# First attention: one set of value sums for two units, with value rows padded by zeros

## What was changed

Two units now write one set of sums. A row of the value tile holds three cells of 9: nine zeros, the 8 values and the one, nine zeros. The first unit of a two takes the last two cells as weights, the second the first two, so each matmul of L285 has 18 weight columns in place of 9, half of them zeros, and the sums of both units stand in 18 rows of each strip. Bank 7 is copied, the strips are added and the reciprocal is taken once for two units; the multiplication is still one instruction for a unit. VectorE writes the zeros and the ones, ahead of its other clearing; before, GpSimd wrote the ones. z now comes two units after its own, and zT, zo and the statistics of the first half move back by two units.

```diff
+CELLS = DH0 + 1
+ZC = 2 * UH * CELLS
+ZSTEP = 64
...
-        vaug = [rb(f"a_v{b}", [P, TPB, H0, DH0 + 1]) for b in range(NB)]
+        vaug = [rb(f"a_v{b}", [P, TPB, H0, 3 * CELLS]) for b in range(NB)]
...
-            at(later, PER * (u + 1) + LEAD + PVLAG + (PER if u < len(UNITS) - 2 else 4 if u < len(UNITS) - 1 else 0), "z", u)
+            if u % 2:
+                i = u // 2
+                late = (2 * PER if i < len(UNITS) // 2 - 2 else PER if i < len(UNITS) // 2 - 1 else 0)
+                at(later, PER * (u + 1) + LEAD + PVLAG + late, "z", i)
...
-        over = PER * (FIRST_HALF + 2) + LEAD + PVLAG + 3
+        over = PER * (FIRST_HALF + 4) + LEAD + PVLAG + 3
...
-                pe.wait_ge(a_oT, u)
+                second = bool(u % 2)
+                v = vaug[b][:, :, :, (1 - second) * CELLS:(3 - second) * CELLS]
+                pe.wait_ge(a_oT, u // 2)
...
-                    done = mm(bank[7][row:row + DH0 + 1, cols], vaug[b][:, kt, UNITS[u][0] * UH + hh, :],
-                              probs[t % PROBS][:, cols], start=(k0 == 0 and part == 0),
-                              stop=(k0 == ROUNDS_PV - 1 and part == 1))
+                    done = mm(bank[7][row:row + 2 * CELLS, cols], v[:, kt, UNITS[u][0] * UH + hh, :],
+                              probs[t % PROBS][:, cols], start=(not second and k0 == 0 and part == 0),
+                              stop=(second and k0 == ROUNDS_PV - 1 and part == 1))
...
-                if r == 2 * (ROUNDS_PV - 1) and 0 <= u < len(UNITS):
+                if r == 2 * (ROUNDS_PV - 1) and 0 <= u < len(UNITS) and u % 2:
...
-                    act.copy(oT[u % 2][:, :], bank[7]).then_inc(a_oT, 1)
+                    act.copy(oT[i % 2][:, :], bank[7]).then_inc(a_oT, 1)
...
+            for b in range(NB):
+                for i in (0, 2):
+                    vec.memset(vaug[b][:, :, :, i * CELLS:(i + 1) * CELLS], 0.0)
+                vec.memset(vaug[b][:, :, :, 2 * CELLS - 1:2 * CELLS], 1.0).then_inc(p_ones, 1)
...
-                        vec.tensor_tensor(zz, o[:, :, :, 0:DH0],
-                                          rden[:, :, :].unsqueeze(3).to_broadcast([P, QT, UH, DH0]), ALU.mult).then_inc(a_dve, 1)
+                        for e in range(2):
+                            pair, half = UNITS[2 * use[1] + e]
...
+                            done = vec.tensor_tensor(zz, o[:, :, e * UH:(e + 1) * UH, 0:DH0],
+                                                     rden[:, :, e * UH:(e + 1) * UH].unsqueeze(3).to_broadcast([P, QT, UH, DH0]),
+                                                     ALU.mult)
+                        done.then_inc(a_dve, 1)
...
-                if u == FIRST_HALF + 3:
+                if u == FIRST_HALF + 5:
                     normals(gp, 0)
```

More of the change, by code:

```diff
@@ L50 @@
 SPLIT = STRIPS // UH
-ZC = UH * (DH0 + 1)
+CELLS = DH0 + 1
+ZC = 2 * UH * CELLS
+ZSTEP = 64
 DEPTH = 2
@@ L164, in program @@
         nmax = [rb(f"a_nmax{i}", [P, QT, P], F32R) for i in range(2)]
-        rden = rb("a_rden", [P, QT, UH])
+        rden = rb("a_rden", [P, QT, 2 * UH])
         zT = [rb("a_zT", [P, BANK])]
@@ L373, in tensor_a @@
                         out = open_soon(use)
-                        pe.wait_ge(a_dve, lturn["z", FIRST_HALF] + 1)
+                        pe.wait_ge(a_dve, lturn["z", FIRST_HALF // 2] + 1)
                         for a in range(4):
@@ L383, in tensor_a @@
                         for q in range(QT):
-                            done = mm(out[:, q * STRIP:q * STRIP + ZC], oT[use[1] % 2][:, q * P:(q + 1) * P], sums[:, :], start=True,
+                            done = mm(out[:, q * ZSTEP:q * ZSTEP + ZC], oT[use[1] % 2][:, q * P:(q + 1) * P], sums[:, :], start=True,
                                       stop=True)
@@ L437, in scalar_a @@
                         b, i = use[1:]
-                        dst = vaug[b][:, 4 * i:4 * i + 4, :, 0:DH0].rearrange("p k h d -> p (k h) d")
+                        dst = vaug[b][:, 4 * i:4 * i + 4, :, CELLS:CELLS + DH0].rearrange("p k h d -> p (k h) d")
                         act.copy(dst, out.rearrange("p (k d) -> p k d", d=DH0)).then_inc(a_act, 1)
@@ L447, in scalar_a @@
                 u, r = divmod(slot - LEAD - PVLAG - 1, PER)
-                if r == 2 * (ROUNDS_PV - 1) and 0 <= u < len(UNITS):
+                if r == 2 * (ROUNDS_PV - 1) and 0 <= u < len(UNITS) and u % 2:
+                    i = u // 2
                     ac.wait_ge(a_pv, 2 * PER * (u + 1))
-                    if u >= 2:
-                        ac.wait_ge(a_later, lturn["z", u - 2] + 1)
-                    act.copy(oT[u % 2][:, :], bank[7]).then_inc(a_oT, 1)
+                    if i >= 2:
+                        ac.wait_ge(a_later, lturn["z", i - 2] + 1)
+                    act.copy(oT[i % 2][:, :], bank[7]).then_inc(a_oT, 1)
         def residual_rows(i, out):
@@ L509, in vector_a @@
                     elif use[0] == "z":
-                        pair, half = UNITS[use[1]]
                         b = 0
@@ L513, in vector_a @@
                             dv.wait_ge(a_dve, lturn["z", use[1] - 1] + 1)
-                        o = out[:, 0:QT * STRIP].rearrange("p (t s) -> p t s", s=STRIP)[:, :, 0:ZC]
-                        o = o.rearrange("p t (h c) -> p t h c", h=UH)
+                        o = out[:, 0:QT * ZSTEP].rearrange("p (t s) -> p t s", s=ZSTEP)[:, :, 0:ZC]
+                        o = o.rearrange("p t (e c) -> p t e c", c=CELLS)
                         vec.reciprocal(rden[:, :, :], o[:, :, :, DH0]).then_inc(v_own, dv.up())
                         dv.wait_ge(v_own, dv.steps)
-                        t0 = b * TPB + half * QT
-                        cols = slice(pair * UH * DH0, (pair + 1) * UH * DH0)
-                        zz = xin[:, t0:t0 + QT, cols].rearrange("p t (h d) -> p t h d", d=DH0)
-                        vec.tensor_tensor(zz, o[:, :, :, 0:DH0],
-                                          rden[:, :, :].unsqueeze(3).to_broadcast([P, QT, UH, DH0]), ALU.mult).then_inc(a_dve, 1)
+                        for e in range(2):
+                            pair, half = UNITS[2 * use[1] + e]
+                            t0 = b * TPB + half * QT
+                            cols = slice(pair * UH * DH0, (pair + 1) * UH * DH0)
+                            zz = xin[:, t0:t0 + QT, cols].rearrange("p t (h d) -> p t h d", d=DH0)
+                            done = vec.tensor_tensor(zz, o[:, :, e * UH:(e + 1) * UH, 0:DH0],
+                                                     rden[:, :, e * UH:(e + 1) * UH].unsqueeze(3).to_broadcast([P, QT, UH, DH0]),
+                                                     ALU.mult)
+                        done.then_inc(a_dve, 1)
                     elif use[0] == "zo":
@@ L571, in gpsimd_a @@
             gps.memset(minus_half[:, :], -0.5).then_inc(p_half, 1)
-            for b in range(NB):
-                gps.memset(vaug[b][:, :, :, DH0:DH0 + 1], 1.0).then_inc(p_ones, 1)
             for g in range(1, NP):
@@ L886, in tensor_b @@
                     "down": down_proj}
-            pe.wait_ge(a_oT, len(UNITS))
+            pe.wait_ge(a_oT, len(UNITS) // 2)
             pe.wait_ge(a_dve, A_OVER - 1)
@@ L1151, in gpsimd_b @@
         def gpsimd_b(gp, after):
-            gp.wait_ge(a_oT, len(UNITS))
+            gp.wait_ge(a_oT, len(UNITS) // 2)
             gps.memset(hTa[0][:, 0:1], 0.0).then_inc(b_zero, 1)
@@ L1833, in constants @@
     col = np.arange(ZC)[None, :]
-    sums = (strip // SPLIT == col // (DH0 + 1)) & (cell == col % (DH0 + 1))
+    sums = (strip // SPLIT == col // CELLS % UH) & (cell == col % CELLS + col // (UH * CELLS) * CELLS)
     c["c_aug"] = np.concatenate([aug.reshape(P, 2 * 3), sums.astype(f)], 1)
```

## The program it belongs to

```python
# x: (2, 1024, 128); 16 heads of 8
q = (x @ Wq).reshape(n, s, 16, 8); k = ...; v = ...
attn = softmax(einsum('nqhd,nkhd->nqkh', q, k) / sqrt(8), axis=-2)
z = einsum('nqkh,nkhd->nqhd', attn, v).reshape(n, s, 128)
x = layernorm(x + (x + z @ Wout))
...   # then two layers of local attention with a feed-forward part, a causal attention, a mixture of experts
```

## Baseline

| | |
|---|---|
| time, median of 3 runs | 509.33 us (509.23 to 509.44) |
| the profiled execution, its own time | 505.17 us |
| its span in the trace (slowest core) | 503.4 us |
| TensorE matmul busy | 445.1 us (88%) |
| VectorE busy | 390.1 us (77%) |
| ScalarE busy | 368.2 us (73%) |
| GpSimd busy | 195.9 us (39%) |
| 120 to 140 us: TensorE / VectorE / ScalarE busy | 19.90 / 17.11 / 16.54 us |
| last copy of bank 7 (L452) begins | 226.2 us |

### Profiler output for the unedited kernel

The page is one execution under the profiler, slowest core; times in us unless marked ns, Lnnn a source line. Parts: engine busy times, 40 slices in busy tenths (PEclk is TensorE's granted clock), DMA queues, the critical chain, the costliest instruction groups (busy, mean ns, idle before and its releaser), DMA issues.

```text
span 503.4 us, 10859 instructions; the slowest of 8 cores (498.7 to 503.4 us)
## 1 busy us (share of the span) xinstructions
PE 445.1 (88%) x4036; PEld 276.0 (55%) x4036; DVE 390.1 (77%) x773; ACT 368.2 (73%) x833; POOL 195.9 (39%) x227
## 2 busy tenths in 40 slices
PE   5899999999999899997678899998989787879995
PEld 2253444444444344443346666666767676657995
DVE  3888888888887888507998999899998886686442
ACT  3468887788887587774397999999998797346451
POOL 8400000002110411006898888788886653220000
PEclk9989999999999899999899999999998898997999
DMA  5122224430000000001101110242444000000000
GB/s 137 25 50 50 50 50 132 128 144 31 1 2 1 0 2 1 2 1 42 43 22 29 26 30 19 52 122 80 140 111 110 19 8 8 10 1 1 1 7 5
DMA packets 23715, 21.29 MB, mean 42 GB/s; under 512 B 10020, under 2 KB 18896, under 8 KB 23280
## 3 DMA queue, kind: packets, MB, share of 16 engines
q1 hardware_dynamic: 23232, 20.42, 15.7%
q10 hardware_dynamic: 432, 0.20, 0.2%
HBM read 12.74 MB, written 0.13 MB: 26 GB/s over the span
## 4 chain that ended last, share of the span: by engine, by line
PE 46%; DVE 27%; DMA 12%; issue 7%; POOL 3%; ACT 2%; SPq 2%; POOLq 0%
PE psum L315 12%; DMA f_h<-x 11%; PE psum L285 11%; DVE a_mx L506 8%; PE psum L384 3%; PE psum L298 3%; DVE b_t L997 3%; DVE b_p L1054 2%; DVE b_pT L1045 2%; PE psum L1518 2%; PE psum L856 2%; DVE b_t L999 2%; SPq L1250 2%; DVE b_t L998 2%; PE psum L1529 1%
## 5 line engine op out<-in xcount | busy, mean ns | idle before, releaser
L506 DVE TENSOR_REDUCE a_mx<-psum 128x1 f32<-128x1024 f32 x128 | 154.8, 1223 | 29.6 <-PE psum L315 29.6
L416 ACT ACTIVATE a_p<-psum 128x512 f32<-128x512 f32 x256 | 139.3, 599 | 39.3 <-PE psum L298 29.5
L315 PE MATMUL psum<-a_k,a_q 64*128 64x512 f32 x256 | 94.0, 454 | 3.0 <-DVE a_mx L506 3.0
L298 PE MATMUL psum<-a_shifted,a_k 64*128 64x512 f32 x256 | 93.7, 445 | 0.2 <-ACT a_shifted L444 0.2
L285 PE MATMUL psum<-a_p,a_v 128*9 128x256 f32 x1024 | 79.5, 385 | 0.2 <-ACT a_oT L452 0.2
L315 PEld LDWEIGHTS psum<-a_k,a_q 64*128 64x128 f32 x256 | 38.8, 187 | 58.8 <-DVE a_mx L506 35.9
L556 POOL CAST a_nmax<-a_mx 128x8 fp32r<-128x8 f32 x16 | 3.2, 197 | 154.8 <-DVE a_mx L506 154.8
L924 ACT ACTIVATE b_p<-b_p,b_mx,b_ss 128x128 f32<-128x128 f32 x128 | 61.4, 482 | 1.1 <-DVE b_mx L1067 0.9
L1192 POOL TENSOR_TENSOR b_ss<-b_ss,minus_half 128x16 f32<-128x16 f32 x16 | 46.6, 2910 | 2.3 <-DVE b_ss L1014 1.5
L1180 POOL TENSOR_TENSOR b_r<-b_t 128x512 f32<-128x512 f32 x32 | 40.6, 1272 | 4.3 <-DVE b_t L999 4.3
L298 PEld LDWEIGHTS psum<-a_shifted,a_k 64*128 64x128 f32 x256 | 38.0, 185 | 6.3 <-ACT a_p L416 4.1
(11 more groups left out here) (215 smaller groups left out, 925.8 us busy)
## 6 DMA issues: line engine op xcount, KB each, us to landing
b_va<-b_v SPq DMA_DIRECT2D x30, 128.0 KB, 2.4
b_rot<-in_c_rot SPq DMA_DIRECT2D x2, 1024.0 KB, 8.7
b_kT<-in_fc_w SPq DMA_DIRECT2D x8, 256.0 KB, 3.4
b_wqkv<-in_wqkv SPq DMA_DIRECT2D x2, 768.0 KB
b_rot<-in_c_rope SPq DMA_DIRECT2D x1, 1024.0 KB, 6.4
a_k<-a_hi SPq DMA_DIRECT2D x28, 32.0 KB
a_q<-a_hi SPq DMA_DIRECT2D x28, 32.0 KB
b_wqkv<-in_proj_w SPq DMA_DIRECT2D x3, 256.0 KB, 3.4
```

The source lines that it names most:

```text
L298: mm(out, krows[g][rows, kt * P:(kt + 1) * P], shifted[u % 2][rows, :], start=True, stop=True).then_inc(a_soon, 1)
L315: done = mm(out[i], qrows[g][rows, q0:q0 + P], krows[g][rows, i * BANK:(i + 1) * BANK], start=True, stop=True)
L416: act.activation(probs[t % PROBS][:, :], out, ACTF.Exp, scale=1.0 / float(DH0) ** 0.5).then_inc(a_act, 1)
L506: vec.reduce_max(mx[u % 2][:, qt, hh:hh + 1], psum[:, 2 * (k % 2):2 * (k % 2) + 2, :].rearrange("p a k -> p (a k)"), AXX).then_inc(a_dve, 1)
```

## Timing with the edit

The edit saved 1.7% of the run time.

The changed kernel takes 500.36 us (499.46 to 501.04, 4 runs) against 509.28 us; the ratio is 0.9832, with a 95% interval of 0.9812 to 0.9853. That is 8.9 us less.

What follows compares the result with a forecast made beforehand. TensorE's order of work was taken to set the first attention's pace. From 509.28 us, -8.6 (z) - 0.5 (waits) + 1.5 (wider loads) + 0.2 (last multiplication) = about -7.4 us; forecast 502.0 us, range 498.5 to 507.0.

Steps and rivals of the forecast that it cites:

- The way: Whole kernel: faster by over 0.2%, chance 0.83; within 0.2%, 0.06; slower by over 0.2%, 0.11.
- the main cause: First attention: TensorE's order of work sets the pace, and the change removes eight of sixteen z from that chain.
- the one on the copies: First attention: the eight ScalarE copies that go were not on the chain, so they give nothing by themselves.
- A z of twice the columns: z on TensorE: bound by loading eight sets of weights, so twice the columns should cost hardly more than 1.07 us.
- Eight z off the path: First attention's chain: eight z at 1.07 us each go, so 8.6 us come off.
- the waits around z: Around z, where the two bank pairs change hands: some 0.5 us more may come off.
- Wider weight loads: Value matmuls of L285: nine zero columns add some 8 ns a load; with one to two of eight exposed, 1 to 2 us.
- The zeros were to lie in a wait: Value tile: memsets of zeros and ones, an estimated 2.2 us ahead of VectorE's first wait, should cost nothing.
- the layernorm's move: First half's layernorm, moved back two units: it stays among maxima, so its cost should stay.
- a last multiplication: At the end, behind the last z: one more multiplication adds about 0.2 us.

## Afterwards

### Why the prediction was right, and where its terms were off

The kernel took 500.36 us in place of 509.28; the forecast was 502.0, faster, with a range of 498.5 to 507.0. The way and the main cause were right. One step failed, the one on the copies, and it hid another: what the z alone were worth was set too high. Two errors nearly cancel, so that the forecast came so close is in part luck.

The main cause: TensorE's order of work sets the pace of the first attention, and eight of sixteen z left that order. A z is four matmuls that add the strips of finished sums and turn them back to rows; before, each of the sixteen units (a pair of heads by half of the queries) had one. A unit with no z takes 10.83 us on the chain of waits, which is the work that ended last, followed back; before, every unit took 11.96. When each z that is left was computed twice on TensorE, with all else as changed, the time went back to that of before (a ratio of 1.0006 to it, 0.9979 to 1.0034); two units then took 23.73 us in place of 22.84, and the 0.89 us between are the second z on the chain. That is 7.1 us for eight. The rest of what came back lies within the interval, and in the profiled execution four cores of that kernel lost clock besides.

**A z of twice the columns was to cost hardly more.** Right: 1.08 us with 36 columns, 1.07 us with 18.

**Eight z off the path were to give 8.6 us, 1.07 us each.** Too much for z alone. With eight z gone, the weights of the values 18 columns wide in place of 9, and ScalarE still copying 512 columns behind each of sixteen units, two units took 23.13 us on the chain, where they took 23.91 us in the kernel before. The wide weights by themselves add 0.08 us to two units, so a z, with all that hangs on it but the copy, was worth 0.86 us there and eight z 6.9 us. The second z of the kernel with z computed twice, 0.89 us, lies close to that.

**The eight copies of the sums by ScalarE that go were to give nothing, as they were not on the chain.** This is the step that failed. It was a true reading of the kernel before and not of the kernel without the z: z filled the time in which TensorE would have waited for ScalarE's copy. With a copy of that size put back into the middle of two units, and the values waiting for it, two units took 23.13 us in place of 22.84, with ScalarE's exponential and copy on the chain. That is 8 x 0.29 = 2.3 us; by the ratios the time rose by 2.0 us, with an interval that reaches from nothing to 4.7 us. So 2.3 us of the gain need the copy to go along with the z.

**0.5 us more was to come off with the waits around z.** No run isolated it. On the chain of before, gaps of 0.02 and 0.04 us stand at each z, which for eight z is this size, and the unit without a z has neither; what they gave is within the 6.9 us.

**Wider weight loads were to cost 1 to 2 us.** On the chain this is too much. A load went from 88 to 96 ns, the 8 ns that were forecast, but a unit with wide weights and nothing shared took 12.00 us in place of 11.96, which is 0.6 us over sixteen units. The time with wide weights alone rose by 1.5 us (0.3 to 2.9), an interval that holds both sizes; the cores' mean granted clock was also lower in those runs, 0.966 against 0.972, and what that took is not separated.

**The zeros were to lie in a wait, the layernorm's move to be neutral, and a last multiplication to add 0.2 us.** The zeros take 2.0 us ahead of a wait of which 1.8 us are left. The layernorm of the first half moved back by two units, alone, gave 1.0005 of the time before (0.9978 to 1.0032): no part of the gain that shows. At the end the reciprocal and the multiplications behind the last z take 0.64 us from first to last, where they took 0.47, so about 0.2 us was right.

The chain's terms are -6.9 us for z, -2.3 for the copies and +0.6 for the wide loads, together -8.6 us. They are one period of two units taken apart, so they add up by construction; the independent measure is the time, which fell by 8.9 us (7.5 to 9.6 by the ratio's interval). The forecast had 8.6 + 0.5 = 9.1 us for z and its waits, and the chain shows 6.9 + 2.3 = 9.2 us for z and copies together. The split between the two holds for this order of removal: taking a copy away while z stood in its place was not tried.

### What to carry to other kernels

Work that is off the chain can come onto it when its neighbour on the chain goes: ask of each wait that the removed work covered how long it lasts without it. Here a copy that was hidden behind z would have eaten 2.3 us of the gain if the change had kept it. Unused columns of a weight tile were cheap here, where 256 columns stream past each load: nine columns of zeros cost 8 ns a load and 0.01 us a burst of eight, and they halved the steps that follow the sums.

### What the runs showed of the hardware that was not expected

In the kernel that computed each remaining z twice, TensorE spent about 2 us on the two z in a row near the end of the first attention, 1.08 and 1.06 us. Within two us behind them, in the profiled execution, four of eight cores fell from a granted clock of 1.00 (2.4 GHz) to 0.50 (1.2 GHz). The timeline of core 5 there (start, length, engine, line, what; L391 and L394 are the two z, L292 the values):

```profile
215.38 1.08 PE L391 MATMUL psum<-a_aug,a_oT 128*128 128x36 f32 x8
216.30 1.06 PE L394 MATMUL psum<-a_aug,a_oT 128*128 128x36 f32 x8
217.29 0.63 PE L292 MATMUL psum<-a_p,a_v 128*18 128x256 f32 x8
...
218.51 1.00 PE L292 MATMUL psum<-a_p,a_v 128*18 128x256 f32 x8
...
220.59 1.06 PE L292 MATMUL psum<-a_p,a_v 128*18 128x256 f32 x8
```

A burst of values took 0.63 us and then, at the lower clock, 1.00 and 1.06 us. The other four cores kept 1.00 with the same instructions, and their last copy began up to 6.5 us earlier; 1.5 us of that lay between these cores at their first z already. With one z in that place no core of the changed kernel fell there in its profiled execution. Why four cores fell and four did not was not tried, and one execution of each kernel does not show that the second z is the cause.
